# PSUM banks in aligned pairs, with one copy over two banks, in an attention and mixture-of-experts kernel

## The chip, the core and the metric

The kernel runs on one core of a Trainium2 chip. The metric is the device time of one execution in microseconds, from runs of the whole kernel; before the change three runs gave a median of 1244.84 us (1240.76 to 1248.43).

## The reference

`x` is 8 batches of 1024 tokens with 128 features. Each token is normalised (layer norm without gain); the result goes through an attention with a first-order kernel and through a mixture of experts, and both are added to `x`. What is computed, with 16 heads of 64:

```
xn  = layernorm(x)
q, k, v = heads(xn @ Wq.T), heads(xn @ Wk.T), heads(xn @ Wv.T)
q, k  = q / max_n |q_n|, k / max_n |k_n|          # per batch and head
num = cumsum(v) + q . cumsum(k v^T)                # causal, along the tokens
den = arange(1, n + 1) + q . cumsum(k)
att = (num / den) @ Wo.T + bo
p   = softmax(xn @ router_w); keep the two largest of 8, normalised
ffn = sum over the two experts of  w * ((silu(xn Wg) * (xn Wu)) Wd)
out = x + att + ffn
```

## The kernel before

Each of the five engines has a hand-written list of work, and semaphores join the lists. There are two large stages. The attention stage takes the first three quarters of the time; in it tokens are also sorted to their experts by GpSimd's scatters. The expert stage runs the sorted rows through the experts in 71 tiles of 256 rows, and sums of the results end the kernel.

The attention works on chunks of 128 tokens: 64 chunks `g`, eight (`c` = 0 to 7) in each batch `b`. The recurrence is cut into half chunks (`t` = 0, 1) of 64 tokens. Heads come in two halves of the partitions (`par`) and two groups of four in the columns (`hg`). While batch `b` is attended to, the keys and queries of batch `b` + 1 are already made: `G` counts pairs of chunks, and each chunk does four of the eight fills of one `G`, keys in even chunks, queries in odd ones.

In a chunk, TensorE (lines 1485 to 1529) does these in a fixed order: `heads_from(g)`, which makes numerators and denominators of all heads in four banks `N` from value sums (L1401), state (L1409) and masked scores (L1420); `values(g + 2)` in two banks; in some chunks a transpose of the next tokens (L1291) or, in chunk 6, the value sums `sums` (L1341); `project(g - 1)` (L1457); `outer(g + 1)` (L1435), the state's increments in four banks `D`; `keys(g + 2)` (L1369); `scores(g + 2)` (L1383); `norms` (L1322), the squared lengths of keys or queries; four times `fill` (L1283 to L1285 in the helper `split3`); in even chunks `logits` (L1314, L1315); and `turn(g)` (L1446), which transposes the finished heads. In chunk 0 `project(g - 1)` stands ahead of `heads_from`, and `scores` are made twice. Chunk 7 has its own order: there the last fills, their norms, `scale_of` and `spread` (L1350) give the scale that the next batch's scores need. This is the batch boundary.

VectorE empties most banks: `heads` (L936 reciprocals, L941 and L945 products into `num`), `state` (L963), `mask` (L928), `copy_fill` (L871), `norm_max` (L882), `values_parts` in chunk 6 (L894, L896, then it frees the bank of the sums), `attended` (L967). ScalarE empties values (L664), keys (L659) and turned heads (L670), and squares what `copy_fill` has copied (L653). In the last batch VectorE works out the rows' positions, and GpSimd scatters rows by them; the first tile of the expert stage is loaded when the scatters have landed.

The eight PSUM banks are given out in one fixed turn: `psum_order` lists every use ("job") in the order in which TensorE takes it, and job number n gets bank n modulo 8. So each job waits until the job eight places earlier has been read, and a bank is freed by the one operation that reads it. `FREED` says by kind which semaphore and value that is:

```
            "f": lambda G, f: (e_f, 8 * G + f + 1),
...
            "N": lambda g, hg, par: (e_num, 4 * g + 2 * hg + par + 1),
...
        def wait_bank(pe, *job):

            n = AT[job] - NB
            if n >= 0:
                s, v = FREED[JOBS[n][0]](*JOBS[n][1:])
                pe.wait_ge(s, v)
```

Of the kernel before, what the change touches and what calls it, by code (L numbers as in the profile page):

```python
# [36 lines left out]
def build(nc, x, wkq, wv, wo, bo, rw, gate_up_w, down_head, down_tail, out):  # L37
# [9 lines left out]
    with ctx:  # L47
# [130 lines left out]
        bank = [ctx.enter_context(nc.psum_tensor(f"bank{n}", [P, 512], f32)) for n in range(NB)]  # L178
# [63 lines left out]
        def uses_x(G):  # L242
            return [("x", G)]

        def uses_logits(G):
            return [("l", G)]

        def uses_fills(G, qk):
            return [("f", G, 4 * qk + g) for g in range(4)]

        def uses_norm(G, qk):
            return [("n", G, qk)]

        def uses_KT(g):
            return [("KT", g, 0), ("KT", g, 1)]

        def uses_S(g):
            return [("S", g, 0), ("S", g, 1)]

        def uses_N(g):  # L260
            return [("N", g, hg, par) for hg in range(2) for par in range(2)]

        def uses_D(g):
            return [("D", g, t, hg) for hg in range(2) for t in range(1 if g % CB == CB - 1 else 2)]

        def uses_V(g):
            return [("V", g, 0), ("V", g, 1)]

        def uses_T(g):
            return [("T", g, 0), ("T", g, 1)]  # L270

        def psum_order():

            for j in range(2):
                yield from uses_x(j)
            for j in range(NCP):
                yield from uses_fills(j, 0)
                yield from uses_logits(j)
                if j < 2:
                    yield from uses_x(j + 2)  # L280
                if j == 3:
                    yield ("VC", 0)
                if j > 0:
                    yield from uses_norm(j - 1, 1)
                yield from uses_fills(j, 1)
                yield from uses_norm(j, 0)
            yield from uses_V(0)
            yield from uses_norm(3, 1)
            yield from uses_V(1)
            yield from uses_KT(0)  # L290
            yield ("C", 0)
            yield from uses_S(0)
            yield from uses_D(0)
            yield from uses_KT(1)
            for g in range(C):
                b, c = g // CB, g % CB
                G, more = NCP * (b + 1) + c // 2, b < B - 1
                if c == 0 and g > 0:
                    yield ("O", g - 1)
                yield from uses_N(g)  # L300
                if c == CB - 1 and more:
                    yield from uses_norm(G, 0)
                    yield from uses_fills(G, 1)
                    yield from uses_V(g + 2)
                    yield from uses_norm(G, 1)
                    yield ("O", g - 1)
                    yield from uses_T(g)
                    yield ("C", b + 1)
                    yield from uses_D(g + 1)
                    yield from uses_KT(g + 2)  # L310
                    yield from uses_S(g + 1)
                    continue
                if g + 2 < C:
                    yield from uses_V(g + 2)
                if c in (0, 2, 4, 5) and more:
                    yield from uses_x(G + (c == 5))
                if c == 6 and more:
                    yield ("VC", b + 1)
                if c > 0:
                    yield ("O", g - 1)  # L320
                if g + 1 < C:
                    yield from uses_D(g + 1)
                if g + 2 < C:
                    yield from uses_KT(g + 2)
                if c == 0:
                    yield from uses_S(g + 1)
                if c < CB - 2:
                    yield from uses_S(g + 2)
                if c == rank_at(b):
                    yield ("R", b)  # L330
                if more:
                    if c > 0:
                        yield from uses_norm(G - 1 + c % 2, 1 - c % 2)
                    yield from uses_fills(G, c % 2)
                    if c % 2 == 0:
                        yield from uses_logits(G)
                yield from uses_T(g)
            yield ("tile",)
            yield ("O", C - 1)

        JOBS = list(psum_order())
        AT = {job: n for n, job in enumerate(JOBS)}

        def pbank(*job):
            return bank[AT[job] % NB]

        def st_no(b, c, t, hg):
            return (4 * CB - 2) * b + 4 * c + 2 * t + hg + 1
# [4 lines left out]
            "f": lambda G, f: (e_f, 8 * G + f + 1),  # L353
# [4 lines left out]
            "KT": lambda g, par: (e_kn, 2 * g + par + 1),  # L358
            "S": lambda g, par: (e_A, 2 * g + par + 1),
# [3 lines left out]
            "T": lambda g, h: (e_nT, 2 * g + h + 1),  # L363
# [263 lines left out]
        def _(act):  # L627
# [19 lines left out]
            def square(G, f):  # L647
                group = 2 * G + f // 4
                act.wait_ge(e_f, 8 * G + f + 1)
# [989 lines left out]
```

## Time and profile before

| | |
|---|---|
| median of three runs, us | 1244.84 |
| lowest and highest, us | 1240.76, 1248.43 |
| span of the profiled execution, us | 1242.8 |
| TensorE busy, us | 1160.1 |
| VectorE busy, us, and instructions | 898.1, 2511 |
| ScalarE busy, us, and instructions | 716.8, 1700 |
| GpSimd busy, us | 322.8 |

The profile is of one execution. Its span runs from the first to the last instruction; the three timed runs were other executions, and what lies around the span is what separates them (the median is 2.0 us above it). Busy time is the union of an engine's instructions, so matmuls that overlap count once. A row of the timeline has its start in microseconds from the span's start, its length, the engine, the line and the operation; several equal instructions in a row are merged (x4), and a bracket gives the idle time ahead of it and who ended it.

### The profile page before, as it was taken

To read this page: it belongs to the slowest core of one execution; us is meant where nothing else is said; L and a number is where in the kernel's file an instruction comes from. 1 tells how busy PE (TensorE), PEld (TensorE's weight loads), DVE (VectorE), ACT (ScalarE), POOL (GpSimd) and SP (SyncE) were. 2 spreads that over 40 slices of the span, in tenths; PEclk is the share of its full clock that TensorE was granted. 3 is DMA by queue.
4 is the path that set the end of the run, shared out by engine and by line. 5 is a ranking of instruction groups with operands and counts; after the bars stand their busy time and mean duration, and the time that the engine had idled before them with its cause. 6 is when DMAs were issued, how large, how long until landed. Compare 5 with 4: busy or idle time off the path is not lost.

```text
span 1242.8 us, 58424 instructions
## 1 busy us (share of the span) xinstructions
PE 1160.1 (93%) x24428; PEld 1034.6 (83%) x24429; DVE 898.1 (72%) x2511; ACT 716.8 (58%) x1700; POOL 322.8 (26%) x459
## 2 busy tenths in 40 slices
PE   6899999999999999999999999999997999999990
PEld 5688888878887888788888878887887999999990
DVE  6888778877887787788878878877883444444445
ACT  5576566646765665656466656656553555555550
POOL 4000111111111111111111111132472555545551
PEclk9999999999999999999999999999997999999995
DMA  7000000000000000000000000001235777777788
GB/s 245 1 4 6 12 12 12 14 12 12 15 12 12 12 17 12 12 12 13 14 12 15 12 12 15 14 21 54 61 105 184 263 266 272 261 270 265 261 299 338
DMA packets 58759, 107.56 MB, mean 87 GB/s; under 512 B 8944, under 2 KB 29552, under 8 KB 58544
## 3 DMA queue, kind: packets, MB, share of 16 engines
q1 hardware_dynamic: 48096, 81.09, 18.9%
q0 software_dynamic: 9152, 19.06, 4.7%
q8 instruction: 178, 2.92, 1.0%
q10 hardware_dynamic: 1296, 4.19, 0.8%
q14 instruction: 37, 0.30, 0.1%
HBM read 28.67 MB, written 24.45 MB: 43 GB/s over the span
## 4 chain that ended last, share of the span: by engine, by line
PE 81%; DVE 10%; issue 3%; POOL 2%; DMA 2%; ACT 1%; SPq 0%; DVEq 0%; POOLq 0%; ACTq 0%
PE bank L1283 12%; PE bank L1285 10%; PE bank L1284 10%; PE bank L1457 8%; PE bank L1569 7%; PE bank L1383 6%; PE bank L1435 5%; PE bank L1322 4%; PE bank L1420 4%; PE bank L1409 4%; PE bank L1369 3%; PE bank L1446 2%; DVE qs L871 2%; PE bank L1401 2%; POOL sorted_tokens L570 1%
## 5 line engine op out<-in xcount | busy, mean ns | idle before, releaser
L515 POOL COPY xn<-meta 128x2 f32<-128x2 f32 x128 | 26.7, 209 | 657.5 <-PE bank L1420 292.8
L1240 DVE TENSOR_TENSOR aT<-bank,aT 128x256 f32<-128x256 f32 (+1 forms) x213 | 90.2, 423 | 146.0 <-ACT aT L786 140.9
L615 POOL DMA_INDIRECT expert_rows<-yt,wdi x142 | 137.3, 967 | 142.5 <-ACT yt L792 120.3
L659 ACT ACTIVATE kn<-bank 128x512 f32<-128x512 f32 x128 | 69.5, 595 | 145.5 <-PE bank L1369 145.5
L1283 PE MATMUL bank<-xTh,Wh 128*128 128x256 f32 x512 | 152.5, 298 | 0.6 <-DVE xs L865 0.6
L677 ACT ACTIVATE qs<-qs,cvec 128x128 f32<-128x128 f32 x480 | 146.1, 394 | 0.2 <-DVE cvec L920 0.2
L1284 PE MATMUL bank<-xTh,Wl 128*128 128x256 f32 x512 | 145.7, 285 | 0.0
L1285 PE MATMUL bank<-xTl,Wh 128*128 128x256 f32 x512 | 145.6, 284 | 0.0
L1283 PEld LDWEIGHTS bank<-xTh,Wh 128*128 128x128 f32 x512 | 98.6, 193 | 47.8 <-issue 44.7
L519 POOL DMA_INDIRECT sorted_tokens<-xn,slot x128 | 124.8, 975 | 52.1 <-POOL xn L515 49.8
L1283 PE MATMUL bank<-xtTh,cw 128*128 128x256 f32 (+1 forms) x426 | 132.3, 311 | 2.1 <-issue 1.8
L1457 PEld LDWEIGHTS bank<-WoT,numT 128*128 128x128 f32 x1024 | 122.4, 194 | 14.1 <-issue 11.9
L664 ACT ACTIVATE vaug<-bank 128x512 f32<-128x512 f32 x128 | 75.3, 596 | 99.2 <-PE bank L1285 94.1
L1457 PE MATMUL bank<-WoT,numT 128*128 128x128 f32 x1024 | 128.8, 279 | 0.2 <-ACT numT L670 0.2
L1285 PE MATMUL bank<-xtTl,cw 128*128 128x256 f32 (+1 forms) x426 | 121.0, 284 | 0.0
L1284 PE MATMUL bank<-xtTh,cw 128*128 128x256 f32 (+1 forms) x426 | 120.7, 283 | 0.0
L945 DVE TENSOR_TENSOR num<-bank,rden 64x256 f32<-64x256 f32 x256 | 108.0, 422 | 8.0
L786 ACT ACTIVATE aT<-bank 128x256 f32<-128x256 f32 (+1 forms) x213 | 81.6, 383 | 52.8 <-PE bank L1285 50.8
L1569 PE MATMUL bank<-dn,aT 128*128 (+1 forms) x864 | 108.9, 276 | 0.9 <-ACT yt L792 0.9
L653 ACT ACTIVATE sq<-qs 128x512 f32<-128x512 f32 x128 | 77.5, 629 | 52.6 <-DVE qs L871 43.7
L928 DVE SCALAR_TENSOR_TENSOR A<-bank,causal 128x512 f32<-128x512 f32 x128 | 81.8, 686 | 35.1 <-PE bank L1383 35.1
L1569 PEld LDWEIGHTS bank<-dn,aT 128*128 128x128 f32 (+1 forms) x864 | 103.3, 192 | 1.2 <-issue 1.1
(216 smaller groups left out, 2683.7 us busy)
## 6 DMA issues: line engine op xcount, KB each, us to landing
cw<-guh SPq DMA_DIRECT2D x71, 352.0 KB
cw<-gul SPq DMA_DIRECT2D x71, 352.0 KB
xt<-sorted_tokens SPq DMA_DIRECT2D x71, 132.0 KB, 2.2
er<-expert_rows SPq DMA_DIRECT2D x15, 512.0 KB, 7.0
xa<-in_x SPq DMA_DIRECT2D x8, 512.0 KB, 10.4
out<-xa ACTq DMA_DIRECT2D x7, 512.0 KB, 5.8
gu<-in_gate_up_w SPq DMA_DIRECT2D x8, 352.0 KB, 3.4
expert_rows<-yt,wdi POOLq DMA_INDIRECT x142, 2.3
```

The source lines that it names most:

```text
L519: pool.indirect_dma_start(xs_d, bass.IndirectOffsetOnAxis(ap=slot[:, g % XR, k:k + 1], axis=0), xn[:, g % XR, :], None).then_inc(c_out[k][ ...
L615: pool.indirect_dma_start(ys_d, bass.IndirectOffsetOnAxis(ap=wdi[:, q:q + 1], axis=0), yt[:, q, :], None).then_inc(f_sc[q], 16)
L677: last = act.activation(q_, q_, ACT.Copy, scale=cvec[:, p:p + 1])
L786: act.activation(aT[0:k, s, t, :], bank[1 + FT * s + t][0:k, 0:W], ACT.Silu).then_inc(f_sl, 1)
L928: dve.scalar_tensor_tensor(A[:, g % 2, par], pbank("S", g, par)[:].rearrange("p (h i) -> p h i", i=DH), 1.0, causal[:].unsqueeze(1).broadc ...
L945: last = dve.tensor_tensor(num[halves(t), 4 * hg:4 * hg + 4, 1, :], v[halves(1 - t), :, 0:DH], rden[halves(1 - t), hg, 1].unsqueeze(2).bro ...
L1240: last = dve.tensor_tensor(a_, bank[1 + FT * s + t][0:k, W:2 * W], a_, ALU.mult)
L1283: pe.matmul(dst, ah, bh, start=start, stop=False)
L1284: pe.matmul(dst, al, bh, start=False, stop=False)
L1285: return pe.matmul(dst, ah, bl, start=False, stop=stop)
L1457: last = pe.matmul(pbank("O", g)[:, 0:D], numT[:, p, :], WoT[:, p, :], start=(p == 0), stop=(p == HP - 1))
L1569: last = pe.matmul(bank[7][:, P * h:P * h + P], aT[0:k, s, t, P * h:P * h + P], dn[0:k, t, bass.ds(ex, 1), :].rearrange("p a f -> p (a f)" ...
```

## The change

PSUM becomes one tensor of eight banks. The uses that are read together are listed in pairs and get two neighbouring banks that start at an even number; single uses (transposes, logits, norms, sums, projections) get one. `place_banks` gives each pair or single the banks whose last use lies furthest back in the list, and keeps for each use the one that held its bank before (`BEFORE`). A pair is read by one operation over both banks, which waits for both matmul groups, and both banks are free when it has ended. `square` likewise takes two fills. `heads` waits for both column groups and then makes two reciprocals and three products where it made four and six. The order of TensorE's matmuls is as before; its waits follow the new table. The same edit as for `values_out` is made in `keys_out`, `heads_out` and `mask`, and `state` reads both column groups in one operation.

```diff
-        bank = [ctx.enter_context(nc.psum_tensor(f"bank{n}", [P, 512], f32)) for n in range(NB)]
+        banks = ctx.enter_context(nc.psum_tensor("banks", [P, NB, 512], f32))
+        bank = [banks[:, n] for n in range(NB)]
...
-                yield from uses_N(g)
+                yield from N(g)
...
+            def N(g):
+                for par in range(2):
+                    yield ("N", g, 0, par), ("N", g, 1, par)
...
-        JOBS = list(psum_order())
-        AT = {job: n for n, job in enumerate(JOBS)}
+        AT, BEFORE = {}, {}
+
+        def place_banks():
+
+            used, holder = [-1] * NB, [None] * NB
+            for n, jobs in enumerate(psum_order()):
+                w = len(jobs)
+                at_ = min(range(0, NB, w), key=lambda k: (max(used[k:k + w]), -used[k ^ 1], k))
+                for i, job in enumerate(jobs):
+                    AT[job], BEFORE[job] = at_ + i, holder[at_ + i]
+                    used[at_ + i], holder[at_ + i] = n, job
...
+        def pair(*job):
+
+            n = AT[job]
+            return banks[:, n:n + 2]
...
-            "f": lambda G, f: (e_f, 8 * G + f + 1),
+            "f": lambda G, f: (e_f, 4 * G + f // 2 + 1),
...
-            "D": lambda g, t, hg: (e_st, st_no(g // CB, g % CB, t, hg)),
-            "N": lambda g, hg, par: (e_num, 4 * g + 2 * hg + par + 1),
-            "V": lambda g, par: (e_v, 2 * g + par + 1),
+            "D": lambda g, t, hg: (e_st, st_no(g // CB, g % CB, t)),
+            "N": lambda g, hg, par: (e_num, 2 * g + par + 1),
+            "V": lambda g, par: (e_v, g + 1),
...
-        def wait_bank(pe, *job):
-
-            n = AT[job] - NB
-            if n >= 0:
-                s, v = FREED[JOBS[n][0]](*JOBS[n][1:])
+        def wait_bank(pe, *jobs):
+
+            for s, v in dict.fromkeys(FREED[BEFORE[job][0]](*BEFORE[job][1:]) for job in jobs if BEFORE[job]):
                 pe.wait_ge(s, v)
...
             def values_out(g):
-                for par in range(2):
-                    act.wait_ge(a_V, 2 * g + par + 1)
-                    act.activation(vaug[:, g % 2, par, :, 0:DH], pbank("V", g, par)[:].rearrange("p (h e) -> p h e", e=DH),
-                                   ACT.Copy).then_inc(e_v, 1)
+                act.wait_ge(a_V, 2 * g + 2)
+                act.activation(vaug[:, g % 2, :, :, 0:DH], pair("V", g, 0).rearrange("p a (h e) -> p a h e", e=DH),
+                               ACT.Copy).then_inc(e_v, 1)
...
             def copy_fill(G, f):
-                dve.wait_ge(a_f, 8 * G + f + 1)
+                dve.wait_ge(a_f, 8 * G + f + 2)
                 dst = ks if f < 4 else qs
-                dve.tensor_copy(dst[:, G % NCP, 2 * (f % 4):2 * (f % 4) + 2, :].rearrange("p h i -> p (h i)"),
-                                pbank("f", G, f)[:]).then_inc(e_f, 1)
+                h = f % 4
+                dve.tensor_copy(dst[:, G % NCP, 2 * h:2 * h + 4, :].rearrange("p (f h) i -> p f (h i)", f=2),
+                                pair("f", G, f)).then_inc(e_f, 1)
...
+            def heads(g):
+                dve.wait_ge(a_N, 2 * g + 2)
+                v = [pair("N", g, 0, par)[:, :, 0:4 * V1].rearrange("p a (h e) -> p a h e", e=V1) for par in range(2)]
                 for par in range(2):
...
+                    dve.reciprocal(rden[:, par], v[par][:, :, :, DH]).then_inc(e_rd, 1)
+                dve.wait_ge(e_rd, 2 * g + 1)
+                dve.tensor_tensor(num[:, :, 0, :].rearrange("p (a h) e -> p a h e", a=2), v[0][:, :, :, 0:DH],
+                                  rden[:, 0].unsqueeze(3).broadcast_to([P, 2, 4, DH]), ALU.mult).then_inc(e_num, 1)
+                dve.wait_ge(e_rd, 2 * g + 2)
+                for t in range(2):
+                    last = dve.tensor_tensor(num[halves(t), :, 1, :].rearrange("p (a h) e -> p a h e", a=2),
+                                             v[1][halves(1 - t), :, :, 0:DH],
+                                             rden[halves(1 - t), 1].unsqueeze(3).broadcast_to([DH, 2, 4, DH]), ALU.mult)
+                    last.then_inc(e_num if t == 1 else e_n1, 1)
 
             def state(g):
                 b, c = g // CB, g % CB
+                dve.wait_ge(a_D, 2 * g + 2)
                 for t in range(1 if c == CB - 1 else 2):
...
                 for hg in range(2):
-                    for par in range(2):
-                        wait_bank(pe, "N", g, hg, par)
                     if hg == 0:
+                        wait_bank(pe, *(("N", g, h, par) for par in range(2) for h in range(2)))
                         pe.wait_ge(e_vc, b + 1)
-                    pe.wait_ge(e_st, st_no(b, c, 0, hg))
+                        pe.wait_ge(e_st, st_no(b, c, 0))
...
                 for hg in range(2):
-                    for t in ts:
-                        wait_bank(pe, "D", g, t, hg)
+                    wait_bank(pe, *(("D", g, t, hg) for t in ts))
```


TensorE, from the end of one chunk to the heads of the next (chunks 18 and 19; names in brackets are semaphores: e_f counts copies of fills, e_mx norms read). Before:

```order
L1314 MATMUL bank<-rwhl,xTh 128x16
L1315 MATMUL bank<-rwhl,xTl 128x8
L1446 MATMUL bank<-ident,num 128x64 [waits e_num,e_n1,e_A]
L1446 MATMUL bank<-ident,num 128x64 x15
L1401 MATMUL bank<-VC,sel 64x260 [waits e_vc,e_st,e_f,e_mx]
L1401 MATMUL bank<-VC,sel 64x260 x3
L1409 MATMUL bank<-st,qs 64x65 x16
L1401 MATMUL bank<-VC,sel 64x260 [waits e_st,e_f]
L1401 MATMUL bank<-VC,sel 64x260 x3
```

After:

```order
L1318 MATMUL banks<-rwhl,xTh 128x16
L1319 MATMUL banks<-rwhl,xTl 128x8
L1446 MATMUL banks<-ident,num 128x64 [waits e_n1,e_num,e_A]
L1446 MATMUL banks<-ident,num 128x64 x15
L1403 MATMUL banks<-VC,sel 64x260 [waits e_vc,e_st,e_f]
L1403 MATMUL banks<-VC,sel 64x260 x3
L1411 MATMUL banks<-st,qs 64x65 x16
L1403 MATMUL banks<-VC,sel 64x260 x4
L1411 MATMUL banks<-st,qs 64x65 x16
```

The second half of `heads_from` waited for a fill's copy of its own; now the first matmul waits for all four banks, which are those of the fills (0, 1) and (2, 3) of the chunk before. Ahead of it the banks were those of a norm and of fills 0 to 2.

TensorE, `outer` in the first chunk of a batch (chunk 16; e_num counts products of `heads`, e_y projections read). Before:

```order
L1291 MATMUL bank<-ident,xn 128x128 [waits n_xn,e_A]
L1291 MATMUL bank<-ident,xn 128x128
L1435 MATMUL bank<-vaug,kn 64x65 [waits e_y,e_num,e_v,e_kn]
L1435 MATMUL bank<-vaug,kn 64x65 x15
L1435 MATMUL bank<-vaug,kn 64x65 [waits e_num]
L1435 MATMUL bank<-vaug,kn 64x65 x15
```

After:

```order
L1295 MATMUL banks<-ident,xn 128x128 [waits n_xn,e_st]
L1295 MATMUL banks<-ident,xn 128x128
L1436 MATMUL banks<-vaug,kn 64x65 [waits e_num,e_v,e_kn]
L1436 MATMUL banks<-vaug,kn 64x65 x15
L1436 MATMUL banks<-vaug,kn 64x65 [waits e_num]
L1436 MATMUL banks<-vaug,kn 64x65 x15
```

The first half waited for a projection and for the second product of the first column group of `heads(16)`; it now waits for both pairs, the second of which is freed by the last product of `heads(16)`.

TensorE, keys, norms and the first fills in the seventh chunk of a batch (chunk 22; e_vcf says that the bank of the value sums is free). Before:

```order
L1369 MATMUL bank<-ident,ks 128x64 [waits e_f,e_num]
L1369 MATMUL bank<-ident,ks 128x64 x15
L1322 MATMUL bank<-sq,nsel 32x512 [waits e_sq,e_v]
L1322 MATMUL bank<-sq,nsel 32x512 x3
L1283 MATMUL bank<-xTh,Wh 128x256 [waits e_xs,e_v]
L1284 MATMUL bank<-xTh,Wl 128x256
L1285 MATMUL bank<-xTl,Wh 128x256
L1283 MATMUL bank<-xTh,Wh 128x256
L1284 MATMUL bank<-xTh,Wl 128x256
L1285 MATMUL bank<-xTl,Wh 128x256
L1283 MATMUL bank<-xTh,Wh 128x256 [waits e_vcf]
L1284 MATMUL bank<-xTh,Wl 128x256
```

After:

```order
L1373 MATMUL banks<-ident,ks 128x64 [waits e_f,e_num]
L1373 MATMUL banks<-ident,ks 128x64 x15
L1326 MATMUL banks<-sq,nsel 32x512 [waits e_sq,e_v]
L1326 MATMUL banks<-sq,nsel 32x512 x3
L1287 MATMUL banks<-xTh,Wh 128x256 [waits e_xs,e_vcf]
L1288 MATMUL banks<-xTh,Wl 128x256
L1289 MATMUL banks<-xTl,Wh 128x256
L1287 MATMUL banks<-xTh,Wh 128x256
L1288 MATMUL banks<-xTh,Wl 128x256
L1289 MATMUL banks<-xTl,Wh 128x256
L1287 MATMUL banks<-xTh,Wh 128x256 [waits e_y]
```

The wait for the value sums has moved from the second fill to the first.

## Rows read from the trace of the kernel before

**Rows 1.** Page of the profile: busy time, and shares of the chain that ended last.

```profile
PE 1160.1 (93%) x24428; PEld 1034.6 (83%) x24429; DVE 898.1 (72%) x2511; ACT 716.8 (58%) x1700; POOL 322.8 (26%) x459
...
PE 81%; DVE 10%; issue 3%; POOL 2%; DMA 2%; ACT 1%; SPq 0%; DVEq 0%; POOLq 0%; ACTq 0%
```

**Rows 2.** Attention stage: length; busy PE, PEld, DVE, ACT, POOL; granted clock; DMA share; GB/s.

```profile
400.00:500.00 100.00, 97.59 (x2537) 85.19 (x2534) 80.81 (x227) 62.97 (x142) 17.14 (x29) 1.00 0.05 14
```

**Rows 3.** Waits of TensorE: engine, line, releaser; us in total, times, longest.

```profile
PE bank L1420 <- issue: 11.9, 11, 1.4
...
PE bank L1322 <- ACT sq L653: 8.3, 8, 1.3
```

**Rows 4.** VectorE's groups by form: count | busy us, mean ns | idle before.

```profile
L945 DVE TENSOR_TENSOR num<-bank,rden 64x256 f32<-64x256 f32 x256 | 108.0, 422 | 8.0
...
L871 DVE COPY ks<-bank 128x512 f32<-128x512 f32 x128 | 85.9, 688 | 3.1 <-PE bank L1285 1.1
...
L1262 DVE TENSOR_TENSOR xa<-xa,er 128x1024 f32<-128x1024 f32 x8 | 9.7, 1218 | 0.0
```

**Rows 5.** ScalarE's groups by form, same columns.

```profile
L653 ACT ACTIVATE sq<-qs 128x512 f32<-128x512 f32 x128 | 77.5, 629 | 52.6 <-DVE qs L871 43.7 <-PE bank L1322 5.2
...
L771 ACT ACTIVATE guh<-gu 128x704 fp32r<-128x704 f32 x8 | 5.7, 800 | 0.0
```

**Rows 6.** Timeline, end of chunk 18: start us, us, engine, line, operation.

```profile
327.56 2.85 DVE L871 COPY ks<-bank 128x512 f32<-128x512 f32 x4
...
329.95 0.72 PE L1446 MATMUL bank<-ident,num 64*128 64x64 f32 x16
...
330.60 0.30 PE L1401 MATMUL bank<-VC,sel 64*64 64x260 bf16 x4
```

**Rows 7.** Timeline, chunk 16, the first of a batch.

```profile
291.67 1.10 PE L1420 MATMUL bank<-vaug,A 64*64 64x65 f32 x60
...
292.37 0.25 DVE L936 RECIPROCAL rden<-bank 128x4 f32<-128x4 f32 x2 [1.48 <-PE bank L1420]
...
292.58 0.42 DVE L941 TENSOR_TENSOR num<-bank,rden 128x256 f32<-128x256 f32 x1
...
293.04 0.88 DVE L945 TENSOR_TENSOR num<-bank,rden 64x256 f32<-64x256 f32 x2
...
294.51 1.16 PE L1435 MATMUL bank<-vaug,kn 64*64 64x65 f32 x64
```

**Rows 8.** Timeline, chunk 22, the seventh of a batch.

```profile
378.67 0.90 DVE L963 TENSOR_TENSOR st<-bank,st 128x260 f32<-128x260 f32 x2 [0.33 <-PE bank L1435]
...
379.48 0.68 DVE L894 CAST VC<-bank 128x512 bf16<-128x512 f32 x1
...
380.20 0.75 DVE L896 SCALAR_TENSOR_TENSOR yv<-VC,negf,bank 128x512 f32<-128x512 bf16 x1
...
380.65 0.39 PE L1283 MATMUL bank<-xTh,Wh 128*128 128x256 f32 x1
...
383.82 0.69 DVE L871 COPY ks<-bank 128x512 f32<-128x512 f32 x1
```

**Rows 9.** Timeline, chunk 23 and the batch boundary.

```profile
387.24 0.25 DVE L936 RECIPROCAL rden<-bank 128x4 f32<-128x4 f32 x2
...
390.39 2.48 DVE L871 COPY qs<-bank 128x512 f32<-128x512 f32 x4
...
390.88 0.40 PE L1283 MATMUL bank<-Wvh,xTh 128*128 128x512 f32 x1
...
391.12 2.42 ACT L653 ACTIVATE sq<-qs 128x512 f32<-128x512 f32 x4 [4.21 <-DVE qs L871]
...
393.68 1.06 PE L1322 MATMUL bank<-sq,nsel 128*32 128x512 f32 x8 [1.25 <-ACT sq L653]
```

**Rows 10.** Timeline of GpSimd in the last batch.

```profile
881.90 0.98 POOL L547 MEMSET blank<- 128x1056 f32 x1 [21.39 <-DVE meta L1041]
...
892.42 0.97 POOL L519 DMA_INDIRECT sorted_tokens<-xn,slot  x1 [0.49 <-PE bank L1420]
```

More of the change, by code:

```diff
@@ L263, in uses_D, with x, logit, fills_of @@
[L263 to L270, printed above, removed]
-        def psum_order():
+        def psum_order():
+            def x(G):
+                return (("x", G),)
+            def logit(G):
+                return (("l", G),)
+            def fills_of(G, qk):
+                for h in range(2):
+                    yield ("f", G, 4 * qk + 2 * h), ("f", G, 4 * qk + 2 * h + 1)
+            def norm(G, qk):
+                return (("n", G, qk),)
+            def both(name, g):
+                return (name, g, 0), (name, g, 1)
+            def N(g):
+                for par in range(2):
+                    yield ("N", g, 0, par), ("N", g, 1, par)
+            def D_(g):
+                for t in range(1 if g % CB == CB - 1 else 2):
+                    yield ("D", g, t, 0), ("D", g, t, 1)
@@ L295, in psum_order @@
+                yield norm(j, 0)
+            yield both("V", 0)
+            yield norm(3, 1)
+            yield both("V", 1)
+            yield both("KT", 0)
+            yield (("C", 0),)
+            yield both("S", 0)
+            yield from D_(0)
+            yield both("KT", 1)
             for g in range(C):
@@ L705, in _ @@
             for j in range(NCP):
-                for f in range(4):
+                for f in (0, 2):
                     square(j, f)
@@ L709, in _ @@
                     x_hi(j + 2)
-                for f in range(4, 8):
+                for f in (4, 6):
                     square(j, f)
@@ L732, in _ @@
                         normalise(CB * (b + 2) + 1)
-                    for f in range(4, 8):
+                    for f in (4, 6):
                         square(G, f)
@@ L762, in _ @@
                 if more:
-                    for f in range(4):
+                    for f in (0, 2):
                         square(G, 4 * (c % 2) + f)
@@ L1104, in _ @@
             for j in range(NCP):
-                for f in range(4):
+                for f in (0, 2):
                     copy_fill(j, f)
@@ L1121, in _ @@
                     batch_stats(1)
-                for f in range(4, 8):
+                for f in (4, 6):
                     copy_fill(j, f)
@@ L1160, in _ @@
                 if c == CB - 1 and more:
-                    for f in range(4, 8):
+                    for f in (4, 6):
                         copy_fill(G, f)
@@ L1192, in _ @@
                         norm_max(G - 1 + c % 2, 1 - c % 2)
-                    for f in range(4):
+                    for f in (0, 2):
                         copy_fill(G, 4 * (c % 2) + f)
@@ L1362, in keys @@
             def keys(g):
-                for par in range(2):
-                    wait_bank(pe, "KT", g, par)
-                pe.wait_ge(e_f, 8 * (g // 2) + 4)
+                wait_bank(pe, ("KT", g, 0), ("KT", g, 1))
+                pe.wait_ge(e_f, 4 * (g // 2) + 2)
                 j, w = g // 2 % NCP, slice(P * (g % 2), P * (g % 2) + P)
@@ L1373, in scores @@
             def scores(g):
-                for par in range(2):
-                    wait_bank(pe, "S", g, par)
+                wait_bank(pe, ("S", g, 0), ("S", g, 1))
                 if g % CB == 0:
```

203 lines of the change are left out of this document (81 added, 122 removed).

## The prediction

> **What bounds the kernel now.** I read the page's busy shares first, then busy time by stage, then what TensorE waits for, then durations by form, and last the timeline around every wait of TensorE that the new bank table makes later. TensorE is busy for 93% of the span and is 81% of the chain that ended last [rows 1]. In a stretch of the attention stage it is busy 97.59 of 100 us at a granted clock of 1.00 (the 2.4 GHz level) while VectorE has 80.81 [rows 2]. So in that stage time is gained only where TensorE stands still, and lost wherever it is made to wait. It stands still little: 8.3 us in 8 waits for ScalarE's squares, one at each batch boundary, and 11.9 us in 11 gaps inside L1420 that no wait explains [rows 3]. The expert stage behind it has no instruction that is changed.
>
> **What is removed.** Per chunk five of ten operations of `heads`, half of the state updates, one of two masks; per four fills two of four copies; on ScalarE half of squares, key, value and turned-head copies. A 256-column operation takes 422 ns, a 512-column copy 688, so a column costs (688 - 422)/256 = 1.03 ns, and a pair copy of 1024 is 688 + 512 x 1.03 = 1.21 us; the SBUF row of 1024 columns, 1218 ns, says the same [rows 4]. Four single copies in a row take 2.48 us from first start to last end [rows 9], so starts are 0.60 apart; two pairs take about 2.36. On ScalarE 512 columns take 629 ns and 704 take 800 [rows 5], 0.89 ns a column, so a pair of squares is 1.09 us. VectorE's busy time falls by some 65 us (64 masks, 112 states, 128 copies, 128 and 64 head products, 128 reciprocals, each saving about 0.16 in duration). None of it is on TensorE, so next to nothing of this is worth time directly. The Trainium skill ("Advanced Engine Details and Errata", The Read-Write Bubble) advises operations of 512 or 1024 elements, since a bubble lies between instructions, and names reading several banks with one instruction. The durations agree, and what the rule would do to the time here is rival (d).
>
> **What is added: the copy starts when the second bank is full, and both banks come free when it ends.** "Matmul starts 0.14 after what it waited for" is the reading used: the last of four squares ends at 391.12 + 2.42 = 393.54, the norms start at 393.68 [rows 9].
>
> *Term 1, fills to heads.* At the end of an even chunk TensorE runs four fills, logits and `turn`, then `heads_from` of the next chunk, whose banks the four fills have just used. VectorE copies each fill as it ends: the four copies end at 327.56 + 2.85 = 330.41, so the last began at 329.72, when the fourth fill was done; L1401 starts at 330.60 straight behind `turn` [rows 6], and needed the third copy alone, done 0.7 earlier. Now it needs the pair of the third and fourth: it begins at 329.72, ends at 330.93, and L1401 starts at 331.07: 0.47 us of stall. In odd chunks `heads_from` gets the first pair's banks, done in time. Chunks 0, 2 and 4 of seven batches: 21 x 0.47 = 9.9 us (chunk 6 comes under term 3). If the pair takes no longer than one single copy this is 0; if it costs two (1.38) it is 0.64 x 21 = 13.4. I take 1.21, to which two rows lead.
>
> *Term 2, heads to outer in chunk 0 of a batch.* There no `project` stands between, so `outer` follows values and transposes at 294.51 [rows 7]. Before, its first half needed a quarter and a half of `heads`, and it did not wait. Now its t = 1 banks are those of par 1, free only at the end of `heads`. That starts with the second a_N, when L1420 ends at 291.67 + 1.10 = 292.77, so at 292.87 instead of 292.37. First product 0.21 later, as now (292.58 - 292.37); the next 0.46 + 0.27 later (293.04 - 292.58, and 256 columns more), the third 0.45 + 0.27, its duration 0.69: end 295.21. `heads` is shorter (2.35 instead of 3.13) and yet `outer` starts at 295.35: 0.84 x 7 = 5.9 us. Bounds: 0 if the values and transposes still cover it, 1.2 x 7 = 8.4 if each product costs the two that it replaces. In the other chunks `project` (16 products, some 1.9 us) or a later start of `outer` leaves room; chunk 4 is the closest, worth perhaps 0.1.
>
> *Term 3, chunk 6 and the batch boundary.* The first of the four fills now gets the bank of the value sums, which the second had. `state` waits for both halves of `outer` and does one operation of 520 columns: it starts at the second half (379.57 - 0.42 = 379.15), ends at 379.84, 0.27 later; the two operations L894 and L896 follow and free the bank at 380.95 + 0.27 = 381.22 plus a semaphore step; the fill starts near 381.40 instead of 380.65 [rows 8]: 0.75 lost. The last single copy began at 383.82 [rows 8], so the last pair begins at 384.57 and ends at 385.78, 1.27 behind. From there VectorE works without a gap up to `heads` at 387.24 [rows 9], now 388.51; 2.38 later, at 390.89, `heads` is done (390.39 before). `heads_from` waited too (385.92 instead of about 384.70), so the next four fills end 1.2 later, near 392.25 (before, the values at 390.88 followed them [rows 9]). The second pair therefore runs 392.3 to 393.5, its squares to 394.6, the norms start at 394.75 instead of 393.68: about 1.1 x 7 = 7.7 us. The stall of `heads_from` in chunk 6 is in this, as the chain runs over VectorE. Bounds: -0.4 x 7 = -2.8 if fill and copies lose nothing (heads -0.77, copies -0.12, last square +0.46); +1.6 x 7 = 11 with the dearer pair.
>
> *Ends.* The first batch's fills meet the same coarser releases, but VectorE sets the pace there and is a little faster: +0.5, between -0.5 and 1.5. In the last batch `outer` of its second chunk waits as in term 2, what VectorE does behind it up to the positions comes later, and GpSimd, which starts its scatters on them at 881.90 and at 892.42 waits once more for TensorE, sets the end of the stage [rows 10]: +1.5, between -1.2 and 2.5.
>
> Sum: 9.9 + 5.9 + 7.7 + 2.0 = 25.5 us on a span of 1242.8, which is 1268.3. The median of the three timed runs, 1244.84, lies 2.0 above the span, so the forecast is 1270.3. A perspective from the Trainium skill ("Perfetto Trace Analysis", Matmuls): groups should rotate through banks so that an evacuation overlaps the next group's matmuls. [...]
>
> **The rivals.**
> (a) *The later releases stay hidden: not slower.* The only effects are the savings, decided at the point where `heads_from` follows `turn`: if the third copy's 0.7 us of room were enough for the pair. Boundary -2.8, last batch -1.2: 1241. For it: VectorE idles 19 us in 100 [rows 2]. Against: the last copy cannot start before 329.72, and L1401 comes 0.88 later [rows 6], shorter than 1.21. Chance 0.08.
> (b) *Only the fills' copies cost*; `heads` ends early enough in chunk 0 and the boundary evens out: 9.9 + 2.0 = 11.9, 1256.7. For it: `heads` gets 0.78 shorter, and each new stall gives VectorE time. Chance 0.20, half of it under 1%.
> (c) *A two-bank operation costs the two it replaces*: 13.4 + 8.4 + 11 + 3 = 36, 1280.6. Against it: the slope of [rows 4]. Chance 0.12.
> (d) *VectorE's share of the chain, 10% or 124 us, shrinks with its busy time* [rows 1]: 124 x 65/898 = 9 us off, 1236. Against it: that share lies mostly at the boundary and in the first batch, where starting later costs more than the saving. Chance 0.03.
> That the change doesn't do what it says: 632 of VectorE's operations and 320 of ScalarE's go in the built order, so I give it nothing.
>
> **How the numbers follow.** The forecast (1262 to 1280) has 0.57. A measurement of this kernel tells about 1% (12.4 us) from no change. Slower by over 1%: 0.57 + 0.10 + 0.12, and a little of what is left, 0.82; within 1%: 0.08 + 0.10 and (d), which is under 1%, less a little, 0.16; faster 0.02. The range for 8 in 10 leaves (a) and (d) out and cuts (b) and (c): 1254 to 1283.
>
> **What would show it.** Right: TensorE gaps of 0.4 to 0.5 ahead of `heads_from` at the ends of chunks 0, 2 and 4, with a VectorE fill copy as releaser; 0.8 ahead of `outer` in chunk 0; 0.7 ahead of the first fill in chunk 6; pair copies near 1.21 us; VectorE's busy time near 830. Wrong: no gap at `heads_from`, or a span under 1256; then either the pair copy is much shorter or TensorE's own gaps inside L1420 have swallowed the waits.

## The result and the profile after

The changed kernel takes 1293.43 us (median of 4 runs, 1289.66 to 1296.1), the one before 1243.46 beside it: a ratio of 1.0402 with a 95% interval of 1.0367 to 1.0437. It is slower by 50 us, where 25.5 were forecast, and lies outside the range of 1254 to 1283. The profiled execution has a span of 1290.4 us, 47.6 longer than before.

The page of the changed kernel, its busy times, the queue of instruction transfers (packets, MB, share of 16 engines) and the shares of the chain that ended last, against [rows 1]:

```profile
PE 1166.0 (90%) x24428; PEld 1035.1 (80%) x24429; DVE 834.8 (65%) x1879; ACT 680.7 (53%) x1380; POOL 321.5 (25%) x459
...
q8 instruction: 178, 2.92, 1.0%
...
PE 82%; DVE 11%; issue 4%; DMA 1%; ACT 1%; POOL 0%; SPq 0%; DVEq 0%; POOLq 0%; ACTq 0%
```

VectorE lost 63 us of busy time and ScalarE 36, as intended. TensorE's busy time grew by only 5.9 us, so the rest of the 47.6, 41.7 us, is time in which TensorE stands. What it waits for, against [rows 3] (engine, line, releaser; us in total, times, longest):

```profile
PE banks L1386 <- issue: 20.9, 23, 2.2
PE banks L1422 <- issue: 12.7, 12, 1.5
PE banks L1403 <- DVE ks L879: 10.5, 28, 0.4
...
PE banks L1326 <- ACT sq L663: 8.0, 8, 1.1
PE banks L1436 <- DVE num L949: 8.0, 9, 2.3
PE banks L1287 <- DVEq L906: 6.0, 8, 1.8
```

The rows with a releaser are the three waits of the forecast, in the places that it named: L1403 is `heads_from` behind a pair of fill copies, L1436 is `outer` behind `heads`, L1287 the first fill of the seventh chunk behind the value sums. The first row is not in the forecast: gaps in the middle of the scores that no semaphore explains, 20.9 us in 23. Before, the scores (L1383) had 3.4 us in 6 of them:

```profile
PE bank L1383 <- issue: 3.4, 6, 1.0
```

The row of that kind in [rows 3], L1420, answers to L1422 here and has hardly grown.

VectorE's and ScalarE's groups by form, against [rows 4, 5] (count | busy us, mean ns | idle before):

```profile
L967 DVE TENSOR_TENSOR st<-banks,st 128x520 f32<-128x520 f32 x112 | 78.4, 700 | 38.8 <-PE banks L1436 36.7
...
L879 DVE COPY ks<-banks 128x1024 f32<-128x1024 f32 x64 | 78.2, 1224 | 26.9 <-PE banks L1289 26.9
...
L945 DVE TENSOR_TENSOR num<-banks,rden 128x512 f32<-128x512 f32 x64 | 44.3, 692 | 0.0
```

```profile
L663 ACT ACTIVATE sq<-ks 128x1024 f32<-128x1024 f32 x64 | 67.5, 1058 | 90.9 <-DVE ks L879 84.9 <-PE banks L1326 6.0
```

A pair copy takes 1.22 us (1.21 forecast), a pair of squares 1.06 (1.09), a first head product 0.69 (0.69). The end of an even chunk in the timeline, against [rows 6] (start us, us, engine, line, operation, [idle before <- releaser]):

```profile
313.72 1.23 DVE L879 COPY ks<-banks 128x1024 f32<-128x1024 f32 x1 [0.22 <-PE banks L1289]
...
313.95 0.72 PE L1446 MATMUL banks<-ident,num 64*128 64x64 f32 x16
...
315.04 0.30 PE L1403 MATMUL banks<-VC,sel 64*64 64x260 bf16 x4 [0.37 <-DVE ks L879]
```

The second pair copy ends at 314.95, `turn` before it, and `heads_from` starts at 315.04 after 0.37 of standing. The first chunk of a batch, against [rows 7]:

```profile
302.90 0.69 DVE L945 TENSOR_TENSOR num<-banks,rden 128x512 f32<-128x512 f32 x1
...
303.62 1.41 DVE L949 TENSOR_TENSOR num<-banks,rden 64x512 f32<-64x512 f32 x2
...
305.18 1.17 PE L1436 MATMUL banks<-vaug,kn 64*64 64x65 f32 x64 [0.77 <-DVE num L949]
...
306.91 1.15 PE L1386 MATMUL banks<-qs,ks 64*64 64x64 f32 x60
...
309.33 1.29 PE L1386 MATMUL banks<-qs,ks 64*64 64x64 f32 x68 [1.27 <-issue]
```

`outer` waits 0.77 us for the end of `heads` (303.62 + 1.41 = 305.03). Two steps on, TensorE stops 60 products into the scores and stands for 1.27. The seventh chunk and the boundary, against [rows 8, 9]:

```profile
396.90 0.38 PE L1287 MATMUL banks<-xTh,Wh 128*128 128x256 f32 x1 [0.61 <-DVEq L906]
...
401.40 0.31 PE L1403 MATMUL banks<-VC,sel 64*64 64x260 bf16 x4 [0.37 <-DVE ks L879]
...
410.25 0.64 PE L1326 MATMUL banks<-sq,nsel 128*32 128x512 f32 x4 [1.11 <-ACT sq L663]
```

**Where the 47.6 us came from.** TensorE's 24,428 matmul records stand in the same order in both kernels. So the step from each start to the next can be compared one for one, and the differences summed by the line of the later record: the scores +21.6 us, the first products of `heads_from` +14.1, `outer` +8.8, fills +6.3, norms +0.4, `turn` -2.9; everything else -2.6, together 45.7. The three waits with what they give back come to 26.8, close to the forecast's 25.5, in part by luck: its terms miss by 1 to 5 us each, some upwards and some downwards. The scores are the missing half.

**What the gaps in the scores are.** The trace's transfer records show one thing at every one of the 23: TensorE goes on 1.2 to 1.65 us after a packet of queue 8 has landed, the queue named "instruction" on the page (2.92 MB in 178 packets, 16 KB each). At the gap above the packet starts at 306.53, lands at 307.94, and TensorE resumes at 309.33. In the table below *fetch gaps* are gaps of over 0.15 us inside one step that end in this way, in the attention stage; *waits* are all other gaps of TensorE of over 0.12 us there; a gap at the first product of a step counts as a wait even where a packet has just landed (some 2 us at most in a kernel). Before, the fetch gaps were 16.2 us in 19; after, 35.9 in 39. The two rows "issue" above are 33.6 us of the latter.

### The profile page after: what moved, and what is told of

Its sections match the earlier page's. It is cut to its first block, busy times and chain, and to the rows that moved or that the text cites. A ratio compares the mean times of both kernels' runs of the same rounds, so it can differ in the third digit from the quotient of the medians.

```text
span 1290.4 us, 57118 instructions
## 1 busy us (share of the span) xinstructions
PE 1166.0 (90%) x24428; PEld 1035.1 (80%) x24429; DVE 834.8 (65%) x1879; ACT 680.7 (53%) x1380; POOL 321.5 (25%) x459
## 3 DMA queue, kind: packets, MB, share of 16 engines
q8 instruction: 178, 2.92, 1.0%
## 4 chain that ended last, share of the span: by engine, by line
PE 82%; DVE 11%; issue 4%; DMA 1%; ACT 1%; POOL 0%; SPq 0%; DVEq 0%; POOLq 0%; ACTq 0%
PE banks L1287 12%; PE banks L1289 10%; PE banks L1288 10%; PE banks L1457 8%; PE banks L1569 7%; PE banks L1386 6%; PE banks L1436 5%; PE banks L1422 5%; PE banks L1411 5%; PE banks L1326 4%; DVE ks L879 3%; PE banks L1373 3%; PE banks L1403 2%; PE banks L1446 1%; PE banks L1549 1%
## 5 line engine op out<-in xcount | busy, mean ns | idle before, releaser
L1244 DVE TENSOR_TENSOR aT<-banks,aT 128x256 f32<-128x256 f32 (+1 forms) x213 | 90.2, 423 | 143.8 <-ACT aT L793 138.4
L1287 PE MATMUL banks<-xTh,Wh 128*128 128x256 f32 x512 | 152.3, 297 | 5.0 <-DVEq L906 4.2
L1288 PE MATMUL banks<-xTh,Wl 128*128 128x256 f32 x512 | 145.4, 284 | 0.0
L1289 PE MATMUL banks<-xTl,Wh 128*128 128x256 f32 x512 | 145.4, 284 | 0.0
L1287 PEld LDWEIGHTS banks<-xTh,Wh 128*128 128x128 f32 x512 | 98.5, 192 | 52.6 <-issue 36.9
L1287 PE MATMUL banks<-xtTh,cw 128*128 128x256 f32 (+1 forms) x426 | 131.5, 309 | 1.9 <-issue 1.8
L1457 PEld LDWEIGHTS banks<-WoT,numT 128*128 128x128 f32 x1024 | 120.8, 192 | 14.3 <-issue 12.0
L1457 PE MATMUL banks<-WoT,numT 128*128 128x128 f32 x1024 | 127.4, 278 | 0.3 <-issue 0.3
L1289 PE MATMUL banks<-xtTl,cw 128*128 128x256 f32 (+1 forms) x426 | 120.3, 282 | 0.0
L1288 PE MATMUL banks<-xtTh,cw 128*128 128x256 f32 (+1 forms) x426 | 120.0, 282 | 0.0
L1569 PE MATMUL banks<-dn,aT 128*128 (+1 forms) x864 | 108.1, 275 | 0.9 <-ACT yt L799 0.9
```

What stands on the lines that cost most here:

```text
L1244: last = dve.tensor_tensor(a_, bank[1 + FT * s + t][0:k, W:2 * W], a_, ALU.mult)
L1287: pe.matmul(dst, ah, bh, start=start, stop=False)
L1288: pe.matmul(dst, al, bh, start=False, stop=False)
L1289: return pe.matmul(dst, ah, bl, start=False, stop=stop)
L1457: last = pe.matmul(pbank("O", g)[:, 0:D], numT[:, p, :], WoT[:, p, :], start=(p == 0), stop=(p == HP - 1))
L1569: last = pe.matmul(bank[7][:, P * h:P * h + P], aT[0:k, s, t, P * h:P * h + P], dn[0:k, t, bass.ds(ex, 1), :].rearrange("p a f -> p (a f)" ...
```

## The experiments

| kernel | us | ratio to before, 95% interval | fetch gaps, us | waits, us |
|---|---|---|---|---|
| before | 1243.46 | | 16.2 | 22.7 |
| changed | 1293.43 | 1.0402 (1.0367 to 1.0437) | 35.9 | 42.3 |
| a_pad78 | 1277.42 | 1.0272 (1.0254 to 1.0289) | 24.2 | 40.6 |
| a_pad32 | 1301.78 | 1.0465 (1.0448 to 1.0483) | 43.9 | 42.8 |
| b_pad78 | 1243.76 | 1.0007 (0.9992 to 1.0022) | 17.9 | 16.6 |
| b_pad32 | 1245.17 | 1.0011 (0.9994 to 1.0027) | 19.1 | 20.7 |
| fills_single | 1258.39 | 1.0130 (1.0098 to 1.0163) | 19.8 | 29.7 |
| heads_single | 1261.26 | 1.0163 (1.0138 to 1.0188) | 14.2 | 40.5 |
| both_single | 1248.97 | 1.0063 (1.0039 to 1.0086) | 13.7 | 31.3 |
| a_waits | 1294.86 | 1.0456 (1.0414 to 1.0497) | 39.5 | 40.0 |
| a_max | 1273.86 | 1.0254 (1.0232 to 1.0275) | 22.0 | 40.9 |
| a_max_pad78 | 1286.56 | 1.0363 (1.0341 to 1.0384) | 28.6 | 38.4 |
| both_pad78 | 1258.8 | 1.0136 (1.0108 to 1.0164) | 20.9 | 25.5 |
| both_pad32 | 1256.31 | 1.0109 (1.0090 to 1.0127) | 18.0 | 30.1 |
| both_same | 1257.98 | 1.0128 (1.0100 to 1.0156) | 18.1 | 30.8 |
| both_same_pad32 | 1257.71 | 1.0119 (1.0097 to 1.0142) | 24.5 | 30.6 |
| both_same_pad78 | 1255.46 | 1.0101 (1.0079 to 1.0123) | 14.1 | 30.7 |
| heads_same | 1273.14 | 1.0235 (1.0205 to 1.0264) | 19.4 | 43.4 |
| fills_same | 1275.56 | 1.0267 (1.0235 to 1.0298) | 32.7 | 30.3 |

Gaps are from one profiled execution each (that of a_max_pad78 is its fastest, 1280.0 us). Two theories stood against each other. P: the fetches are late because of their place; the change shortened TensorE's instruction stream by some waits, and the blocks now begin at unlucky products. W: the fetches are late because of the new waits. Both take a fetch to be the reading of the next 16 KB block of TensorE's instructions.

**Moving the program in the stream.** While TensorE has no input yet, it turns the identity a number of times, so that all behind it stands later in its stream:

```diff
             pe.wait_ge(s_const, 15)
+            for _ in range(78):
+                pe.transpose(pbank("x", 0)[:, 0:P], ident[:], ident[:])
             transpose_x(0)
```

a_pad78 and a_pad32 do this to the changed kernel, b_pad78 and b_pad32 to the one before.

> The changed kernel with 78 more transposes of the identity on TensorE before its first transpose, while TensorE has no input yet, so that everything behind stands 78 matmul records (156 instructions with their weight loads) later in its instruction stream. Theory P (place in the stream): the 21 us of gaps in the scores come from instruction fetches of 16 KB, whose boundaries fall into the densest stretch; with the boundaries moved by 78 records of 126 the gaps of that kind in the attention stage fall from 36 us to about 16 to 22 (those in the scores under 8), the waits stay at 42 us, and the time is 14 to 20 us under the changed kernel's, near 1276. Theory W (the gaps belong to the new waits or to the pair operations): they stay, gaps in the scores near 21 us, time within 4 us of 1293.

> As the last with 32 transposes. P: gaps of that kind at about 23 to 30 us in the attention stage, time 6 to 13 us under the changed kernel's, near 1283. W: no difference, within 4 us of 1293.

> The kernel before with 78 transposes. P: the gaps behind instruction fetches move to other lines, and their sum changes by something between -8 and +12 us from 16.2; the time follows it one for one, between 1236 and 1256. W: sum and time as before, 1243 within 4.

> The kernel before with 32 transposes. P: other lines, the sum between 8 and 28 us, the time following it one for one. W: 1243 within 4.

The changed kernel moved by -16 and +8 us with 40.6 and 42.8 us of waits: it was the fetch gaps that changed, to 24.2 (16 to 22 by P) and to 43.9. That they depend on place is shown, and W alone is out. For a_pad32 the expectation had the sign wrong, so I could not foretell a place. Its rows:

```profile
PE banks L1386 <- issue: 24.4, 28, 1.6
PE banks L1422 <- issue: 15.0, 12, 2.3
PE banks L1403 <- DVE ks L879: 10.5, 28, 0.4
```

But the kernel before hardly moved: 16.2, 17.9 and 19.1 us at the three places. Place alone doesn't explain why all places of the changed kernel are worse.

**Undoing the pairs of fills, of heads, of both; and the stream's length.** fills_single copies each bank by itself again, heads_single has `heads` of the kernel before; both keep the table of aligned pairs and every other pair:

```diff
-            "f": lambda G, f: (e_f, 4 * G + f // 2 + 1),
+            "f": lambda G, f: (e_f, 8 * G + f + 1),
...
-            "N": lambda g, hg, par: (e_num, 2 * g + par + 1),
+            "N": lambda g, hg, par: (e_num, 4 * g + 2 * hg + par + 1),
```

with `copy_fill`, `square` and `keys` on the first count, and `heads` and `turn` on the second. a_waits puts met waits back ahead of the second half of `heads_from`.

> The changed kernel with the fills' copies as before, one bank each with its own semaphore step; bank table, all other pairs and TensorE's instruction stream (its matmuls and number of waits) as changed. Waits as forecast: the 28 gaps of 0.37 us at heads_from go (10.4 us by the waits, up to 13 by start-to-start), the gap of 0.61 at the first fill of chunk 6 stays and the norms at the boundary wait little longer. P: the gaps behind instruction fetches stay near 36 us, as the stream has not moved: 1279 to 1283. W (the fetch gaps come with these waits): they fall by 8 or more as well: 1268 to 1273.

> The changed kernel with heads as before (ten operations of 256 columns, banks released one by one), stream and table as changed. The 7 waits of 0.78 us ahead of outer in chunk 0 go, and some of the last batch: 5 to 8 us. P: fetch gaps as they were, 1285 to 1289. W: the fetch gaps in the scores of chunk 1, right behind that wait, go too (7 times 1.0): 1277 to 1282.

> Both undone; left of the change are the table of aligned pairs and the pairs of masks, states, keys, values, turned heads and squares. Waits down by 18 to 21 us. P: fetch gaps near 36 us, 1271 to 1276. W: fetch gaps down to the 16 to 19 of the kernel before, 1250 to 1256.

> The changed kernel with the waits ahead of the second half of heads_from put back where the kernel before has them (already met, so they hold nothing up): only TensorE's instruction stream gets longer, by 74 waits over the program. P: waits as changed (42 us); the fetch boundaries drift from batch to batch, and the fetch gaps come out somewhere else between 20 and 44 us, the time following one for one (1277 to 1302). W: fetch gaps and time as changed, 1293 within 4.

The waits went where forecast: without the fills' pairs `heads_from` waits little (1.1 us in place of 11.5). The fetch gaps fell as W has it, to 19.8, 14.2 and 13.7, though the times came 10, 16 and 1 us below W's ranges. But these three were not what I meant them to be: in them I had merged two waits on one semaphore into one, and the products at which TensorE resumes show a shorter stream (records 3489, 6263, 9036 in place of 3481, 6246, 9012). a_waits kept 39.5, with the time of the changed kernel, which fits both theories. So the merged waits needed a kernel of their own.

**The same stream with all waits.** a_max is the changed kernel with such waits merged; a_max_pad78, both_pad78 and both_pad32 put transposes in front.

```diff
-            for s, v in dict.fromkeys(FREED[BEFORE[job][0]](*BEFORE[job][1:]) for job in jobs if BEFORE[job]):
-                pe.wait_ge(s, v)
+            most = {}
+            for job in jobs:
+                if BEFORE[job]:
+                    s, v = FREED[BEFORE[job][0]](*BEFORE[job][1:])
+                    k, top = most.get(id(s), (s, 0))
+                    most[id(s)] = s, max(v, top)
+            for s, v in most.values():
+                pe.wait_ge(s, v)
```

> The changed kernel with one wait for each semaphore where it had two on the same one (the larger value): the conditions are the same, and TensorE's stream is now that of the three kernels with single operations, so that these four can be compared with nothing moved. P (place alone): the fetch gaps are those of the three, 14 to 20 us, waits 42 us, and the time 1272 to 1277. W (waits bring fetch gaps): fetch gaps stay near 36 us and the time at 1289 to 1296.

> The last with 78 transposes in front. P: fetch gaps as in both_pad78 within 5 us, waits 42 us. W: fetch gaps at least 10 us above both_pad78.

> Heads and fills single, 78 transposes in front. P: fetch gaps anywhere between 14 and 44 us, the same as a_max_pad78. W: 12 to 20 us whatever the place, and the time 1246 to 1254.

> Heads and fills single, 32 transposes in front. P: fetch gaps between 14 and 44 us, the time following one for one. W: 12 to 20 us, 1246 to 1254.

a_max has as many instructions of TensorE's as both_single, and where both stop they resume at the same records (2987, 5131, 10677, 11810), so these differ by pair releases alone: 22.0 us of fetch gaps against 13.7, and 28.6 against 20.9 at the other place. Both theories hold a part: at one stream the releases bring 8 us, and the step from the changed kernel's stream to a_max's, with the same conditions and 41 us of waits, takes 14 us off the fetch gaps and 20 us off the time. The 7.7 us between a_max_pad78 and both_pad78 lie between what P (within 5) and W (at least 10) had forecast. Without the pair releases three places gave 13.7, 18.0 and 20.9.

**The changed kernel's own stream.** both_same, heads_same and fills_same undo both or one, and wait as often as the changed kernel does at every matmul (a second time for a value already passed, where merging would drop a wait):

```diff
+            for s, v, seen in most.values():
+                for n in range(len(seen)):
+                    pe.wait_ge(s, v - n)
```

> Heads and fills single, TensorE's stream that of the changed kernel (as many waits at the same matmuls). If place alone made the 20 us: fetch gaps 33 to 38 us, waits about 28, time 1268 to 1274. If the waits make them at any place: 14 to 19 us, time 1249 to 1255. If both, as in the last set: 22 to 30 us, 1257 to 1266.

> The same at the place where the changed kernel had 43.9 us of fetch gaps. Place alone: 41 to 46. Waits alone: 14 to 19. Both: 28 to 38.

> The same at the place where the changed kernel had 24.2 us. Place alone: 22 to 27. Waits alone: 14 to 19, time 1248 to 1254. Both: 14 to 20.

> Only heads as before, at the changed kernel's own TensorE stream. If the fetch is held by outer's wait on the end of heads: the fetch for the scores starts 1.5 to 1.7 us after the first half of heads, the fetch gaps in the scores fall from 21 to under 8 us and all of them from 36 to 17 to 24, and the time to 1264 to 1272. If the fills' pairs bring them: gaps stay over 30 us, 1283 to 1288.

> Only the fills' copies as before, at the same stream. If outer's wait holds the fetch: fetch gaps stay at 29 to 36 us, only the waits at heads_from go (10 to 13 us), 1276 to 1283. If the fills' pairs bring the fetch gaps: 18 to 22 us, 1262 to 1268.

Resume points agree (2979, 5745, 8259, 11025), and TensorE has as many semaphore instructions in all four (943). At the three places the fetch gaps are 18.1 against the changed kernel's 35.9, 24.5 against 43.9, 14.1 against 24.2: the pair releases bring 10 to 19 us of them. For both_same and its two shifts the expectations had set ranges for place alone, waits alone and both together: place alone is out at all three, and 24.5 lies between the other two. One at a time it is `heads` that does most: heads_same has 19.4, fills_same 32.7. Their times, 1273.1 and 1275.6, came 1.1 above and 0.4 below the ranges of the reading that their gaps bear out. What TensorE waits for in heads_same, in fills_same, and in both_same:

```profile
PE banks L1435 <- issue: 12.6, 12, 2.1
PE banks L1339 <- ACT sq L673: 10.3, 8, 1.7
...
PE banks L1416 <- DVE ks L889: 9.2, 28, 0.3
...
PE banks L1449 <- DVE num L963: 4.9, 14, 1.0
PE banks L1399 <- issue: 4.2, 10, 0.8
```

```profile
PE banks L1396 <- issue: 16.9, 23, 1.7
PE banks L1432 <- issue: 13.2, 12, 1.5
```

```profile
PE banks L1435 <- issue: 13.1, 12, 1.8
...
PE banks L1399 <- issue: 2.7, 7, 0.8
```

The scores (the second "issue" row of the first and third, the first row of the second) have 4.2 us with `heads` undone and 16.9 with the fills undone.

**How `heads` delays a fetch.** Four places of three kernels at the same stream; operations from the timelines, packets from the transfer records:

```
                        awaited part    outer    packet          scores go on
                        of heads ends   starts   starts, lands   at the new block
changed,    chunk 16       305.03       305.18   306.53, 307.94  309.33, after 1.27 us
heads_same, chunk 16       296.64       297.23   298.16, 299.31  no gap
changed,    chunk 18       334.59       334.92   336.27, 337.45  338.80, after 1.10 us
both_same,  chunk 18       320.03       321.71   321.71, 322.77  no gap
```

The packet starts 1.50, 1.52, 1.68 and 1.68 us after the part of `heads` whose banks the first half of `outer` needs, however long TensorE is still busy with other work. The four are picked; over all 23 gaps of the changed kernel in the scores the packet starts 1.06 to 2.06 us after the end of `heads` at 21 and later at two, both in the last batch. The same 23 packets of heads_same start 1.36 to 2.22 us after the awaited part, but anywhere from 1.17 before to 1.48 after the start of `outer`. What sets the spread is open. In chunk 18 of the changed kernel `outer` hardly stands still:

```profile
333.04 1.95 PE L1457 MATMUL banks<-WoT,numT 128*128 128x128 f32 x16
333.18 1.41 DVE L949 TENSOR_TENSOR num<-banks,rden 64x512 f32<-64x512 f32 x2
334.92 1.18 PE L1436 MATMUL banks<-vaug,kn 64*64 64x65 f32 x64
...
338.80 0.44 PE L1386 MATMUL banks<-qs,ks 64*64 64x64 f32 x10 [1.10 <-issue]
```

In chunk 16 of heads_same the awaited part is done at 295.76 + 0.88 = 296.64, before TensorE has come to `outer`. A wait of 0.34 us for the second column group has moved into the middle of `outer`, so that much of the gap's 1.27 us is not gained:

```profile
295.76 0.88 DVE L963 TENSOR_TENSOR num<-banks,rden 64x256 f32<-64x256 f32 x2
...
297.23 0.70 PE L1449 MATMUL banks<-vaug,kn 64*64 64x65 f32 x32
298.27 0.70 PE L1449 MATMUL banks<-vaug,kn 64*64 64x65 f32 x32 [0.34 <-DVE num L963]
...
299.53 2.27 PE L1399 MATMUL banks<-qs,ks 64*64 64x64 f32 x128
```

In both_same the first half of `heads` is done at 319.15 + 0.88 = 320.03, while `project` runs to 321.7:

```profile
319.15 0.88 DVE L963 TENSOR_TENSOR num<-banks,rden 64x256 f32<-64x256 f32 x2
319.83 1.95 PE L1470 MATMUL banks<-WoT,numT 128*128 128x128 f32 x16
...
321.71 1.17 PE L1449 MATMUL banks<-vaug,kn 64*64 64x65 f32 x64
...
323.44 1.20 PE L1399 MATMUL banks<-qs,ks 64*64 64x64 f32 x64
```

So the next block is fetched ahead of the products being run, but at these places not before `outer`'s wait is met. A wait that is met just in time costs no idle time where it stands, and takes away the lead of the next fetch. What then runs is a dense stretch: `outer` (15 ns from start to start), `keys` (32 ns) and scores (16 ns), in chunk 16 the 126 records up to the gap in some 2.4 us. That is less than the 2.80 us there from the packet's start to the first product of the new block (2.53 in chunk 18).

## Why the prediction was wrong

- *What bounds the kernel*: right. TensorE's work is unchanged and 63 us off VectorE gave nothing.
- *Durations*: right to 0.03 us (above), and with them rival (c) is out. The slope of 266 ns over 256 columns is 1.04 and not 1.03, which makes the pair copy 1.22, as measured. The 624 operations listed at 0.16 each are 100 us of durations (96 went); the 65 is busy time, where overlaps count once.
- *Term 1*, 9.9 us: right in place and cause, a little too high. The stall is 0.37 us of idle time (0.47 forecast) at 28 places, 10.5 us by the row of waits; by starts it is 14.1 at L1403. Seven of the 28 are the seventh chunks, which the forecast counted under term 3, so its own 21 have 7.9. fills_same confirms the cause: waits fall by 12.0 us.
- *Term 2*, 5.9 us: right at its place as idle time, 0.74 to 0.78 us (0.84 forecast) seven times, 5.4 us. But undoing it (heads_same) leaves the waits at 43.4 us: `outer` still has 4.9 in 14 waits, and the norms wait 10.3 in place of 8.0.
- *Term 3*, 7.7 us: right in its first part (0.61 us at the first fill, 0.75 forecast). The chain to the norms failed: their wait is 1.11, before 1.25 [rows 9]. TensorE arrives later by the two stalls, 0.61 + 0.37, and the squares with it: 0.84 a batch, 5.9 us.
- *Ends*, 2.0 us: not borne out in the last batch. `outer` waits 2.3 us there (0.2 before), but `turn` waits 0.5 (3.2 before) and the first expert tile 1.3 (3.1 before).
- *The step that failed* is in term 2: "In the other chunks `project` (16 products, some 1.9 us) or a later start of `outer` leaves room". For TensorE's idle time that holds, to 0.6 us in all outside the last batch. But term 2 priced the wait of `outer` by the idle time ahead of it alone, so that a wait without idle time cost nothing, and the forecast left the "issue" gaps of [rows 3], 11.9 us that no wait explains, as they were. They are late instruction fetches, and the wait of `outer` for the whole of `heads` makes more of them late. Of the 20.9 us of gaps in the scores 7.2 follow the seven waits of chunk 0; the rest lies in the other chunks, where the term had perhaps 0.1. By heads_same the wait's price in fetch gaps is 35.9 - 19.4 = 16.5 us at the changed kernel's own stream, against the 19.7 that they grew.
- *The rivals* were all made from waits and durations. None had a cost that a wait causes two steps later. The signs named for being right came nearly all (gaps of 0.37, 0.77 and 0.61 us, copies of 1.22, VectorE's 834.8) with the time 23 us above the forecast: they tested the terms in the sum, and not the one left out.

The Trainium skill ("Advanced Engine Details and Errata", Sequencer Loop, Engine Queue Depths and ISA Cache) says that an engine's sequencer reads instructions and pushes them into a queue, 64 deep on TensorE, where they wait for their semaphores, and that a line of its instruction cache is 16 KB, 256 instructions. This case agrees on the 16 KB and on the 256: TensorE resumes at points 125.7 matmul records apart, and from record 3481 to record 6246, 22 packets on, it has 5,631 instructions with weight loads and waits, 256.0 each. That a fetch is held back until the wait ahead of it is met is what the delays of 1.06 to 2.06 us above show. The depth of the queue no run here shows.

How far place and releases multiply stays open: over the streams run, the kernels with pair releases of both have 22.0 to 43.9 us of fetch gaps, those without 13.7 to 24.5, and which products are unlucky I could not foretell. That both_same is still 1.3% (15 us) slower than before was not taken apart: the table of aligned pairs and the pairs that it keeps were not undone; 5.5 us of waits at the first fill of the seventh chunk and 4.4 at `outer` are in it. None of the kernels run beats the one before.

## What to carry to other kernels

Merging operations on an engine that isn't the bound paid nothing here, and every merged release moves a wait on the bound engine to the end of the longer operation; price that wait by the last bank, at each user of each bank. Then look at what stands behind the wait: where the bound engine runs many short instructions (here 126 in 2.4 us), a wait that is met just in time can still cost, because the instructions behind it are read late. Read "issue" rows beside the instruction queue's packets before taking them for fixed.

## What the runs showed of the hardware

Two kernels that differ only in 46 transposes done while TensorE had no input (a_pad78 and a_pad32) take 1277.4 and 1301.8 us, 1.9% apart, with 40.6 and 42.8 us of waits. So in this kernel 1.9% hung on where the 16 KB blocks begin, and a comparison of two versions whose streams differ in length can carry such a difference. The kernel before, without the pair releases, stayed within 0.2% at the same shifts. A fetch, from the wait that holds it back to the first product of the new block, took 305.03 to 309.33, 4.3 us, of which the packet itself was 1.4.
